# Reordering the overlapped steps of a delta-rule attention and mixture-of-experts layer on five engines

**Trace summary.** One profiled execution on the slowest core, in us unless ns is written; L12 is line 12 of the kernel. 1 busy time (PEld: TensorE's weight loads), 2 busy tenths in 40 slices (PEclk: granted clock), 3 DMA queues, 4 the chain that ended last, 5 costly groups with the idle time before them and its releaser, 6 DMA issues. The chain is left out here.

```text
span 1798.6 us, 49119 instructions
## 1 busy us (share of the span) xinstructions
PE 1614.6 (90%) x19538; PEld 1421.6 (79%) x19538; DVE 1173.1 (65%) x3540; ACT 951.3 (53%) x2085; POOL 753.9 (42%) x707
## 2 busy tenths in 40 slices
PE   6689999899989899898989899898989899899798
PEld 6578888888878888888888888888878888886455
DVE  4746667576776667676766667676766667676653
ACT  5455554555555555555555555555555545563231
POOL 4434444344434444344434444444434433453251
PEclk8889999999999999999999999999999999999899
DMA  7123333332333333333333333332333333348947
GB/s 269 55 88 114 113 121 93 105 115 89 120 114 108 114 110 105 104 116 93 118 111 109 114 106 109 105 114 88 122 99 122 114 101 98 119 162 285 275 84 216
DMA packets 106242, 221.01 MB, mean 123 GB/s; under 512 B 22288, under 2 KB 72864, under 8 KB 88992
## 3 DMA queue, kind: packets, MB, share of 16 engines
q0 software_dynamic: 21936, 140.00, 24.5%
q1 hardware_dynamic: 84048, 77.86, 14.3%
q10 hardware_dynamic: 32, 0.01, 0.0%
HBM read 193.44 MB, written 24.37 MB: 121 GB/s over the span
## 5 line engine op out<-in xcount | busy, mean ns | idle before, releaser
L955 ACT ACTIVATE step_place<-chain_q,step_place 128x128 f32<-128x128 f32 x372 | 109.8, 366 | 515.1 <-DVE step_place L1255 515.1
L1788 PE MATMUL bank_p<-xt_hi,w_hi 128*128 128x256 f32 x1024 | 228.4, 306 | 12.1 <-DVE step_place L1230 10.2
L729 POOL TENSOR_TENSOR step_place<-step_place 128x512 f32<-128x512 f32 x64 | 66.7, 1043 | 401.0 <-DVE step_place L1325 401.0
L776 POOL TENSOR_TENSOR att_lo<-expert_place,att_hi 128x512 fp32r<-128x512 f32 x128 | 163.2, 1293 | 168.0 <-ACT expert_place L983 168.0
L1788 PE MATMUL bank_p<-xt_lo,w_hi 128*128 128x256 f32 x1024 | 212.7, 290 | 0.0
L1788 PE MATMUL bank_p<-xt_hi,w_lo 128*128 128x256 f32 x1024 | 211.8, 289 | 0.0
L1237 DVE SCALAR_TENSOR_TENSOR step_place<-step_place,bank_p 128x512 f32<-128x512 f32 x128 | 87.5, 684 | 162.9 <-ACT bank_p L924 162.8
L1788 PEld LDWEIGHTS bank_p<-xt_hi,w_hi 128*128 128x128 f32 x1024 | 165.0, 199 | 23.6 <-issue 18.7
L712 POOL TENSOR_TENSOR step_place<-step_place 128x512 f32<-128x512 f32 x128 | 173.5, 1356 | 4.2 <-DMA step_place<-beta_all 4.2
L1788 PEld LDWEIGHTS bank_p<-xt_lo,w_hi 128*128 128x128 f32 x1024 | 166.0, 199 | 0.0
L1788 PEld LDWEIGHTS bank_p<-xt_hi,w_lo 128*128 128x128 f32 x1024 | 165.4, 199 | 0.0
(11 more groups left out here) (279 smaller groups left out, 4589.5 us busy)
## 6 DMA issues: line engine op xcount, KB each, us to landing
wo<-wo_parts POOLq DMA_DIRECT2D x124, 1024.0 KB, 5.3
step_place<-beta_all SPq DMA_DIRECT2D x64, 256.0 KB, 3.2
expert_place<-in_L_ffn_w_dram SPq DMA_DIRECT2D x24, 512.0 KB, 7.2
expert_rows<-rows_place SPq DMA_DIRECT2D x136, 32.0 KB, 3.3
turned<-in_L_attn_x_dram SPq DMA_DIRECT2D x16, 256.0 KB, 4.0
rows_place<-in_L_attn_x_dram SPq DMA_DIRECT2D x256, 16.0 KB, 3.4
expert_sums<-rows_place SPq DMA_DIRECT2D x256, 16.0 KB, 2.4
x_normed_t<-turned SPq DMA_DIRECT2D x16, 256.0 KB, 2.0
```

The costliest lines, as they stand in the source:

```text
L776: nc.gpsimd.tensor_tensor(lo, copy, hi.bitcast(fp32), ALU.subtract).then_inc(s["att_split"], 1)
L955: ins = nc.scalar.activation(to[:, j, :], t[:, at:at + DK], ACT.Copy, scale=rd[:, seg, r:r + 1])
L1788: ins = mm(out, w[:, g, m, c, col], x[:, c, :, :], start=i == 0, stop=i == len(parts) - 1)
```

**Timings so far.**

- time, median of 3 runs: 1801.88 us (1801.67 to 1803.41)
- the profiled execution's own time: 1800.4 us
- its span: 1798.6 us
- TensorE busy: 1614.6 us (90%)
- weight loads of TensorE busy: 1421.6 us (79%)
- DVE busy: 1173.1 us (65%)
- ScalarE busy: 951.3 us (53%)
- GpSimd busy: 753.9 us (42%)
- mean granted TensorE clock: 0.973 of full speed
- TensorE busy in 0 to 45, 45 to 90, 90 to 135 us: 29.57, 31.49, 38.83 us
- TensorE busy in 600 to 900 us: 273.85 us

**Computes.**

```python
def step(carry, seg):                       # 32 segments of 64 tokens, in order; 16 heads of 128
    mem, z = carry
    qq, kk, vv = seg                        # from layernorm(x) @ Wq, Wk, Wv
    sigma_q = elu(qq) + 1.0
    att_dot = softmax(where(causal_mask, qq @ kk.T / scale, -inf)) @ vv
    att_mem = sigma_q @ mem / (sigma_q @ z)
    sigma_k = elu(kk) + 1.0
    delta = vv - sigma_k @ mem / (sigma_k @ z)
    mem_new, z_new = mem + sigma_k.T @ delta, z + sigma_k.sum(...)
    att = beta * att_mem + (1.0 - beta) * att_dot
    return (mem_new, z_new), att.reshape(B, 64, 16 * 128) @ Wo
x = x + attention(layernorm(x))
x = x + moe(layernorm(x))                   # 32 experts, 4 per token, and shared experts
```

**Change tried.** Only orders change; each instruction is still there. In the steps:

- DVE: the memory's changes (`state_last`, `state`) come first, then `masked` and the two `sigma_k`, the second behind `inverse`. `picks` goes ahead of `sigma_q(n + 2, 0)`, `out_add` ahead of the router's `gate_groups` and `gate_picks`.
- TensorE: the side job's transposes come ahead of both query projections, where they stood between the two; `attended_transposes(n, 1)` goes between the two key projections, where it stood ahead of both.
- ScalarE: the copy of the transposes ahead of both `queries`; `attended` seg 1 behind the first `keys`.

Around the first steps: group one's weights are loaded ahead of Wo; the splits of Wo and of the weights move between other work on ScalarE, GpSimd and DVE.

```diff
 # loads
+        load_w(1)
         land_wo(0)
         land_wo(1)
-        load_w(1)
...
 # GpSimd, before the steps
-        wo_low(0)
         values_of(0)
...
+        shift(0)
+        scale(0)
+        wo_low(0)
         wo_low(1)
-        shift(0)
-        wo_high(2)
-        wo_low(2)
-        scale(0)
-        wo_high(3)
-        wo_low(3)
...
 # GpSimd, a step
                     shift(n + 1)
+                if n == 0:
+                    wo_high(2)
+                    wo_low(2)
...
                     values_of(n + 1)
+                if n == 0:
+                    wo_high(3)
+                    wo_low(3)
...
 # ScalarE, before the steps
             values(0, seg)
-        wo_high(0)
         split_hi(1, 0)
...
-        wo_high(1)
         exponentials(0)
         for h in range(2):
             queries(1, h)
+        wo_high(0)
...
         probabilities(0)
+        wo_high(1)
+        split_hi(2, 0)
...
 # ScalarE, a step (attended(n, seg) now does one seg; split_hi moves too)
-                if two:
-                    queries(n + 2, 0)
                 if g == 1 and not last:
                     x_turn(blk + 2)
                 if g == 3 and not first and not last:
                     side_x1t(blk)
                 if two:
-                    queries(n + 2, 1)
+                    for h in range(2):
+                        queries(n + 2, h)
...
                     probabilities(n + 1)
                 if n:
-                    attended(n)
+                    attended(n, 0)
                 if two:
-                    for h in range(2):
-                        keys(n + 2, h)
+                    keys(n + 2, 0)
+                if n:
+                    attended(n, 1)
+                if two:
+                    keys(n + 2, 1)
...
 # DVE, a step (split_lo moves too)
-                if one:
-                    sigma_k(n + 1, 0)
                 if 1 <= n <= FINAL:
                     state_last(n - 1, 1)
                     state(n - 1, 1)
                 state_last(n, 0)
                 state(n, 0)
                 if one:
+                    masked(n + 1)
+                    sigma_k(n + 1, 0)
+                inverse(n, 1)
+                if one:
                     sigma_k(n + 1, 1)
-                    masked(n + 1)
-                inverse(n, 1)
                 delta(n, 1, [H3])
...
                     delta(n + 1, 0, [0, 1, 2])
+                if g == 2 and blk > 1:
+                    picks(blk - 1, bank_s)
                 if two:
                     sigma_q(n + 2, 0)
+                if n >= 2 and one:
+                    out_add(2 * n - 3)
+                if two:
+                    sigma_q(n + 2, 1)
                 if g == 0 and blk > 1:
                     gate_groups(blk - 1)
                 if g == 1 and blk > 1:
                     gate_picks(blk - 1)
-                if g == 2 and blk > 1:
-                    picks(blk - 1, bank_s)
-                if n >= 2 and one:
-                    out_add(2 * n - 3)
-                if two:
-                    sigma_q(n + 2, 1)
...
 # TensorE, a step
-                if two:
-                    if first and g + 2 < NG:
-                        pe.wait_ge(s["w_lo_done"], 3 * (g + 2) + 1)
-                    pe.wait_ge(s["ksig_ready"], 2 * (n + 1) + 1)
-                    project_t(0, g2, 0).then_inc(s["q_mm"], 1)
...
                     x1_transposes(blk)
                 if two:
-                    pe.wait_ge(s["ksig_ready"], 2 * (n + 1) + 2)
-                    project_t(1, g2, 0).then_inc(s["q_mm"], 1)
+                    if first and g + 2 < NG:
+                        pe.wait_ge(s["w_lo_done"], 3 * (g + 2) + 1)
+                    for h in range(2):
+                        pe.wait_ge(s["ksig_ready"], 2 * (n + 1) + h + 1)
+                        project_t(h, g2, 0).then_inc(s["q_mm"], 1)
...
                     probability_transposes(n + 1)
-                    attended_transposes(n, 1)
                 if two:
...
-                    for h in range(2):
-                        pe.wait_ge(s["q_sig"], 2 * (n + 2) + h + 1)
-                        project_t(h, g2, 1).then_inc(s["k_mm"], 1)
+                    pe.wait_ge(s["q_sig"], 2 * (n + 2) + 1)
+                    project_t(0, g2, 1).then_inc(s["k_mm"], 1)
+                if one:
+                    attended_transposes(n, 1)
+                if two:
+                    pe.wait_ge(s["q_sig"], 2 * (n + 2) + 2)
+                    project_t(1, g2, 1).then_inc(s["k_mm"], 1)
```

More of the change, by code:

```diff
@@ L967, in probabilities, with attended @@
                                  bank_s[:, :], ACT.Copy).then_inc(s["pt_ready"], 1)
-        def attended(n):
+        def attended(n, seg):
             blk, g = divmod(n, NG)
@@ L977, in attended @@
                 act.wait_ge(s["wo_moved"], 16 * (QS - 1))
[L978 to L983, removed]
+            act.wait_ge(s["att_mm"], 2 * n + seg + 1)
+            hi, _, copy = att_parts(n, seg)
+            got = seg_bank[seg][:, :].rearrange("p (b a m) -> p b a m", b=B, a=PIECES)
+            nc.scalar.activation(hi, got, ACT.Copy)
+            nc.scalar.activation(copy, got, ACT.Copy).then_inc(s["att_ready"], 1)
         def wo_high(c):
@@ L1029, in body @@
                 if first and g + 2 < NG:
-                    split_hi(g + 2, 0)
+                    split_hi(g + 2, 1)
                 if one:
@@ L1033, in body @@
                         key_rows(n, h)
-                if first and g + 2 < NG:
-                    split_hi(g + 2, 1)
                 if one:
@@ L1061, in body @@
                 if n:
-                    attended(n)
+                    attended(n, 0)
                 if two:
-                    for h in range(2):
-                        keys(n + 2, h)
+                    keys(n + 2, 0)
[3 more added lines that the diff above has]
+                    keys(n + 2, 1)
                 if n == 0:
-                    attended(n)
+                    attended(n, 0)
+                    attended(n, 1)
                 if first and g + 2 < NG:
                     split_hi(g + 2, 2)
+                if first and g + 3 < NG:
+                    split_hi(g + 3, 0)
         def logits_exp(blk, bank=bank_s):
@@ L1502, in _ @@
         split_lo(1, 2)
+        split_lo(2, 0)
         def shared_mul(g, fc):
@@ L1569, in body @@
                 if first and g + 2 < NG:
-                    split_lo(g + 2, 0)
                     split_lo(g + 2, 1)
@@ L1594, in body @@
                     gate_picks(blk - 1)
-                if g == 2 and blk > 1:
-                    picks(blk - 1, bank_s)
-                if n >= 2 and one:
-                    out_add(2 * n - 3)
-                if two:
-                    sigma_q(n + 2, 1)
                 if first and g + 2 < NG:
                     split_lo(g + 2, 2)
+                if first and g + 3 < NG:
+                    split_lo(g + 3, 0)
                 if g == 0 and not last:
@@ L2134, in body @@
                     pe.wait_ge(s["xt_lo_ready"], blk + 2)
-                if two:
-                    if first and g + 2 < NG:
-                        pe.wait_ge(s["w_lo_done"], 3 * (g + 2) + 1)
-                    pe.wait_ge(s["ksig_ready"], 2 * (n + 1) + 1)
-                    project_t(0, g2, 0).then_inc(s["q_mm"], 1)
-                elif one:
-                    pe.wait_ge(s["ksig_ready"], 2 * (n + 1) + 2)
-                    pe.wait_ge(s2["shared_arrived"], 64)
-                    shared_half(0, 0, 0)
                 if one:
@@ L2156, in body @@
                 if two:
+                    if first and g + 2 < NG:
[3 more added lines that the diff above has]
+                        project_t(h, g2, 0).then_inc(s["q_mm"], 1)
+                elif one:
                     pe.wait_ge(s["ksig_ready"], 2 * (n + 1) + 2)
-                    project_t(1, g2, 0).then_inc(s["q_mm"], 1)
+                    pe.wait_ge(s2["shared_arrived"], 64)
+                    shared_half(0, 0, 0)
                 if g == 3 and not first and not last:
```

**Predicted.** TensorE was taken as the bound, so only its idle time could change. Gains of 17 + 28 + 12 + 24 - 8 + 8 = 81 us, less about 8 for ScalarE's chains, gave 73 us: 1729 us, range 1697 to 1765.

**After the run.** Faster: a run takes 1.7% less time than it did.

| | before | after |
|---|---|---|
| time, median of 3 runs | 1801.88 us | 1771.13 us (1770.32 to 1771.97) |
| the profiled execution's own time, its span | 1800.4, 1798.6 us | 1771.97, 1770.2 us |
| TensorE busy | 1614.6 us (90%) | 1616.1 us (91%) |
| TensorE busy in 600 to 900 us | 273.85 us | 281.58 us |
| TensorE busy in 45 to 90 us | 31.49 us | 25.74 us |

The ratio is 0.9827, 95% interval 0.9805 to 0.9849: 30.75 us faster, where 73 us were predicted. The time lies above the range of 1697 to 1765 us.

A forecast was written before the change was run, and what follows sets the result against it.

The forecast's parts named there:

- The start: First steps: group one's weights no longer queue behind Wo, ScalarE's splitting leaves the queries' way; about 8 of 10.0 us gained.
- The memory's changes first: DVE in each step: the memory's changes no longer stand behind a key map; about 12 of 16.9 us gained.
- The picks: Pick transposes ahead of both query projections: about 17 of 36.3 us gained, as TensorE then runs into the query map.
- The additions: Projected rows added earlier on DVE, a key projection ahead of the transposes needing it: about 28 of 34.8 us gained.
- The block transposes: Two projections as cover instead of one: waits of 15.4 and 11.5 us go nearly whole, about 24 us gained.
- a new wait: TensorE waits for the normalised rows, which are now wanted earlier; put at 8 us lost.
- The reserve of 8 us for ScalarE's chains: Some of the 81 us gained turns into waits for ScalarE's chains, which have little slack; about 8 us.
- the prediction's strongest way to a slower kernel: Second copies, behind three key activations on ScalarE, come late: 99 us over some 62 steps, about 1820 us; slower: 0.07.

**Why the prediction was wrong.**

The kernel became 30.75 us faster, where 73 us were predicted. The main cause of what was measured: the new order inside the steps takes TensorE's waits away and wins 42.8 us by the medians (1758.87 us with the steps' order alone, 1801.65 us before), and the new order of loads and splits around the first steps loses (1814.7 us with that alone, 13 us more than before; in the traces about 10 us of it at the start). The direction and the bound were right: TensorE's busy time stays (1614.6 and 1616.1 us), and the time follows its idle time. Three terms of the predicted sum failed: the start had the wrong sign, and those for the memory's changes and for the picks were too large.

- **The start, predicted as 8 us of gain, lost some 10 us.** The prediction read the 10.0 us wait for the first query maps as a matter of the weights behind Wo and of ScalarE's splitting. With both out of the way the wait is still 8.15 us: ScalarE stood idle for 8.00 us (8.74 before) until GpSimd's shift of the softmax, which comes after the values of step 0, which wait for the betas (GpSimd idle until 24.29 us). And the change put GpSimd's split of Wo's first quarter behind that chain, so that its store, in the load queue ahead of group two's weights, held those loads until 40.75 us (29.53 us before). With the store put behind these loads they were issued at 29.29 us, the scores' wait in step 1 fell from 6.67 to 2.31 us, and of the 11.6 us by which step 3 came late 4.6 went. The 6.99 us wait for Wo's last quarter remained; the prediction had named that wait but counted only 2 us for it and for all else. What that wait is worth by itself was not measured.

- **The memory's changes first, predicted as 12 us.** Between steps 3 and 61 the waits for these changes sum to 26.6 us before and 27.4 us after. In the steps of groups 1 to 3 they fell from some 20 to some 5 us, but in the group-0 step DVE comes late for another reason: the router's groups now stand behind the additions, beside GpSimd's subtractions, where one operation lasts 1.28 us (0.17 before), and the next block's statistics follow; TensorE then waits 1.20 us, 15.7 us in 13 blocks. The group-0 step (the time from DVE's row maximum of one step to that of the next, where group 0's side job lies in it) became 0.73 us slower (23.94 to 24.67 us). With these statistics moved into an earlier hole the wait was gone from the steps (22.7 to 5.2 us in all) and the group-0 step took 23.83 us, though the query maps' wait took 16 us back. With the key maps back in front the kernel took 1774.74 us against 1771.13; where the clock stayed up, its group-0 step was 0.6 us longer. So the new place of the memory's changes helped, and another part of the same change took that back.

- **The picks, predicted as 17 us.** TensorE ran into the query maps as expected. But the picks themselves still came late: in a group-2 step it waits 0.60 us for them and 1.43 us for the map instead of 2.79 us for the picks, that is 0.76 us gained, or 10 us in 13 blocks. What failed is that the end of the deltas, behind which the picks come, was taken as given. DVE had the statistics of the block's result ahead of them, two of whose tiny operations last 1.20 and 1.22 us beside a GpSimd operation, before the change and after it. With these statistics moved to the end of the step, and nothing else, the two waits were one of 0.52 us, the group-2 step took 23.05 us instead of 26.14 and the kernel 1730.7 us: 40.4 us less than the changed kernel.

- **The additions, predicted as 28 us.** Their wait, 34.8 us, went whole.

- **The block transposes, predicted as 24 us less 8 us of a new wait.** The waits of 15.4 and 11.5 us went whole; new ones for the normalised rows (11.2 us, of which 3.0 were there before) and for the logits' exponential (5.6 us) came: 13.1 us net against 16.

- **The reserve of 8 us for ScalarE's chains.** In the steps the copies of the attended rows, the prediction's strongest way to a slower kernel, cost TensorE some 0.2 us at a time, 5.5 us in all, and the query maps, which wait for ScalarE, 7.9 us in the group-1 steps: 13.4 us.

Together the steps had been predicted to win 65 us, with the reserve taken off; steps 3 to 61 won 40.8 us in the traces. The clock explains next to nothing of that gap: in the 13 blocks TensorE's granted clock fell from 1.00 to 0.50 (1.2 GHz) 13 times before the change and 15 times after it. It is a cost that the prediction did not count and that the change left in place: with the same two waits a group-2 step takes 26.15 us where the clock falls and 24.82 us where it does not, 1.3 us each time. Of the 3.1 us by which the group-2 step became shorter with the result's statistics at its end, that is 1.3 us, and the waits are 1.8.

What stays open: how much of the 42.8 us each part of the steps' order brings was not tried part by part, but for the memory's part; and the clock's fall is not the same in every run of one order (the steps alone spread from 1744.73 to 1764.35 us, with mean granted clocks of 0.977 to 0.970), so that differences of some 10 us between such kernels can't be put down to their edit without the interval's trace.

**What to carry to other kernels.**

When a wait is removed, follow the engine that it waited for further back: what stands ahead of it in that engine's program order sets where the next wait appears, and a side job of small operations is best put where that engine idles anyway (40.4 us here for one moved call). A queue that carries both loads and stores stands at the first store whose data is not there, so put loads that are ready ahead of it. And where TensorE is the bound, look at the granted clock behind its waits: short waits can go on costing after they have ended, here 1.3 us for each fall of the clock beside 1.8 us for the waits themselves.

**What the runs showed of the hardware.**

DVE operations of the scalar form on 2 to 8 numbers per row take 0.17 us alone, and up to 1.28 us when a GpSimd operation of 1.2 to 1.3 us has just begun; they end within 0.03 us of it (in the four pairs of one group-2 and one group-0 step). In ten group-2 steps of two other kernels the first of these operations took 0.17 us although a GpSimd operation began within 0.02 us of it, as in the steps where it took 1.20, and the GpSimd operation took 1.23 us instead of 1.19 or 1.20. The Trainium skill (SBUF — State Buffer, "Who interferes with whom") says that GpSimd and DVE share a pair of ports, which such an operation in its two-port mode takes as a whole, so that whichever starts later is blocked until the other ends; the traces agree, down to operations of two numbers per row, and in the ten steps that escaped it would be DVE that came first, by less than the 0.02 us that the rows can tell.

TensorE's granted clock fell from 1.00 to 0.50 after two waits of 0.60 and 1.43 us with some transposes between them, in each of the 12 group-2 steps of the changed kernel that have both, and stayed at 1.00 in all of these steps where one wait of some 0.5 us was left. But the same two waits do not decide it: with the next block's statistics moved, the clock fell behind them in four blocks and stayed up in four. Before the change it fell behind one wait of 2.8 us in ten blocks of 13. The Trainium skill (TensorE: Matmul & The Clock Gate, "What's actually happening") says that a gate sets the clock by how busy the engine has been recently; the traces agree in that each of these falls stands behind such waits, with 0.63 us against 0.40 us for the second pair of projection matmuls after the wait at the two levels.
